# Rewriting the two self-attention layers of a two-layer perceiver: scores in 32-row strips, one masked copy, a new order of a tile

## Chip, cores and metric

One core of a Trainium2 chip. The metric is device microseconds of one execution, the median of three runs. TensorE is called PE, VectorE DVE, ScalarE ACT and GpSimd POOL, as in the profile; PEld is PE's loading of stationary operands.

## What is computed

The kernel runs a perceiver of depth two on x, 32 batches of 64 tokens with 256 features in fp32. Each depth has a cross-attention to 256 context tokens, a self-attention over the 64 tokens, and a mixture of experts with a router. The change is in the two self-attentions, here cut to what matters:

```
layer 0: z = layernorm(layernorm(x)) * gamma + beta
         q, k, v = heads of layernorm(x) @ W_qkv    (16 heads of 16 features)
         p = softmax(q k^T / sqrt(16)) per batch and head, 64 x 64
         x = x + z + (p v) @ W_proj + b_proj
layer 1: the same with Wq, Wk, Wv, Wo and their biases, one layernorm, x + attention,
         and a causal mask: key k is seen by query q only if k <= q
```

## The kernel before, in words

x is cut into 16 tiles of 128 rows, two batches each. All five engines run their own program, written out by hand; semaphores order them. A layer is a prologue, a loop over the tiles (software-pipelined: while the scores of tile t are made, the probabilities of tile t-1 are turned and multiplied by the values, and the output of tile t-2 is projected) and an epilogue. The four layers' programs (`cross`, `self`, `cross`, `self`, with routers and experts between) follow one another on each engine. No DMA is issued in the self layers; SP's queue does nothing for them.

One tile of `self_*` before the change (lines 647 to 1049):

- **PE** (`self_tensor`, L710): the scores of each of the two batches are 8 matmuls (L682). The stationary operand is a block-diagonal copy of the queries (`qbd`, two heads by 64 queries), the moving one the keys of both batches, 128 columns, so that half of each 128x128 result belongs to the other batch and is left unread. Then come the transposed y of tile t+1 (L651), its query and key projections (L657, L664), 8 transposes of the probabilities of tile t-1 (L688, each two heads of 64 keys), 8 products with the values (L697), which take block-diagonal probabilities `pT_blocks`, the output of t-2 (L706) and the values of t (L670). An fp32 matmul is two records in the trace, a transpose one.
- **DVE** (`self_vector`, L914): per batch the row maxima of the scores (L875) and the subtraction (L876); in the causal layer before these a multiplication of the scores by a 0/1 mask (L863). It also copies the upper half of the transposed probabilities (`high`, L889), evicts the context of t-1 (L898, L903), adds the output of t-2 to x (L912), normalises tile t+2 (L101, and L76 to L79 and L844 where there is a second norm), sums the exponentials (L883, L884), and takes the moments of x of tile t-2 (L76, L78, L79).
- **ACT** (`self_scalar`, L803): evicts transposed y, q, k, v, the lower half of the transposed probabilities (`low`, L799), and takes the exponentials of a whole tile (L794).
- **POOL** (`self_gpsimd`, L1018): writes `qbd` with 4 multiplications by a head mask (`spread`, L1000), multiplies the exponentials by the inverse sums (L1009), adds the bias (L989 to L993), takes the second norm's rstd (L977), and in the causal layer adds -10000 at masked places (L1015).

PSUM has 8 banks of 512 fp32 columns: four for the scores, one for the context, three in `ring` for everything else. The transposed probabilities go through `ring` (`T_SLOT`, L640), the two batches' contexts share a bank.

The cross layers already use a form that the change brings to the self layers: queries spread by head parity (`qm`, L573), scores in strips of 32 rows (L220), values 32 columns at a time (L249), context evicted in two halves (L474, L478).

```
for p in range(NP):                                         # L680, scores of one batch
    nc.tensor.matmul(m.scores[:, n * P:(n + 1) * P], m.qbd[:, c, p, :],
                     m.K[:, 0, p // PG, 0:P], start=True, stop=True)
```

Of the kernel before, what the change touches and what calls it, by code (L numbers as in the profile page):

```python
# [6 lines left out]
I32 = mybir.dt.int32  # L7
# [5 lines left out]
P = 128  # L13
D = 256
# [537 lines left out]
def cross_gpsimd(nc, pool, m, L, s):  # L552
# [74 lines left out]
    with pool.Fori(0, LOOP_TILES // 2) as i:  # L627
# [12 lines left out]
T_SLOT = [2, 0]  # L640
SELF = ["yT_in_psum", "yT_ready", "q_in_psum", "q_ready", "qbd_ready", "k_in_psum", "k_ready", "v_in_psum",
        "v_ready", "scores_in_psum", "scores_taken", "exp_done", "inv_ready", "probs_ready", "pT_in_psum",
        "pT_low_ready", "pT_high_ready", "context_in_psum", "context_ready", "out_in_psum", "bias_added",
        "context_chain", "sum_chain"]


def self_tensor(nc, pe, m, L, s):
    def transpose_y(t, c):
        pe.wait_ge(m.norm.y_ready, L.ys + t + 1)
        for d in range(DC):  # L650
            last = nc.tensor.transpose(m.ring[0][:, d * P:(d + 1) * P], m.y[:, c, d * P:(d + 1) * P], m.ident[:, :])  # L651
        last.then_inc(s.yT_in_psum, 1)

    def query(t, c):
        for g in range(DC):
            for d in range(DC):
                last = nc.tensor.matmul(m.ring[1][:, g * P:(g + 1) * P], L.wq[:, d, g * P:(g + 1) * P],  # L657
                                        m.yT[:, c, d, :], start=d == 0, stop=d == DC - 1)
        last.then_inc(s.q_in_psum, 1)

    def key(t, c):
        for g in range(DC):
            for d in range(DC):
                last = nc.tensor.matmul(m.ring[2][:, g * P:(g + 1) * P], L.wk[:, d, g * P:(g + 1) * P],  # L664
# [9 lines left out]
    def scores(t, c, first=False):  # L674

        pe.wait_ge(s.k_ready, L.first + t + 1)
        pe.wait_ge(s.qbd_ready, (L.first + t) * BT + c + 1)
        if not first:
            pe.wait_ge(s.scores_taken, (L.first + t) * BT + c - 1)
        for p in range(NP):  # L680
            n = c * NP + p
            last = nc.tensor.matmul(m.scores[:, n * P:(n + 1) * P], m.qbd[:, c, p, :],  # L682
                                    m.K[:, 0, p // PG, 0:P], start=True, stop=True)
        last.then_inc(s.scores_in_psum, 1)

    def turn(t, c, r):
        for j in range(PG):
            last = nc.tensor.transpose(m.ring[T_SLOT[r]][:, j * P:(j + 1) * P],  # L688
                                       m.probs[:, c, (r * PG + j) // 2, (j % 2) * P:(j % 2 + 1) * P], m.ident[:, :])
        last.then_inc(s.pT_in_psum, 1)  # L690

    def product(t, c, r):

        pe.wait_ge(s.pT_low_ready, 2 * (L.first + t) + r + 1)
        pe.wait_ge(s.pT_high_ready, 2 * (L.first + t) + r + 1)
        for j in range(PG):
            last = nc.tensor.matmul(m.context[32 * j:32 * j + 32, r * D:(r + 1) * D],  # L697
                                    m.V[:, c, 0, 32 * (r * PG + j):32 * (r * PG + j) + 32],
                                    m.pT_blocks[:, r, j, :, :], start=True, stop=True)
        if r == 1:  # L700
            last.then_inc(s.context_in_psum, 1)

    def output(t):
        pe.wait_ge(s.context_ready, L.first + t + 1)
        for g in range(DC):
            last = nc.tensor.matmul(m.ring[1][:, 0:D], m.contextT[:, 0, g, :], L.wo[:, g, :],  # L706
# [3 lines left out]
    def tile(t, c, stage=None):  # L710

        scores(t, 0, stage == 0)
        if stage not in (0, 1):
            output(t - 2)
        scores(t, 1, stage == 0)
        if stage != "last":
            if stage != 0:
                pe.wait_ge(s.v_ready, L.first + t)
            transpose_y(t + 1, 1 - c)
        if stage != 0:  # L720
            pe.wait_ge(s.probs_ready, L.first + t)
# [1201 lines left out]
```

## Time and profile before

| | us |
|---|---|
| median of 3 runs (1528.18 to 1535.66) | 1534.33 |
| the profiled execution, its time | 1533.62 |
| its span, first to last instruction | 1531.7 |
| PE, DVE, ACT, POOL busy in it | 1319.2, 1037.9, 646.8, 723.6 |
| first self layer, first transposed y (L651) to last addition to x (L912) | 337.69 to 533.64 |
| second self layer, likewise | 1104.86 to 1314.74 |

The span is that of the trace; the execution's own time holds 1.9 us more around it. Busy times are averages over stages with different limits, so a stage is read by itself: by its windows, and by the start of the same instruction one tile later, which gives the pitch of a tile. The last two lines of the table are the two stages that the change touches.

### The profile page before, as it was taken

To read this page: it belongs to the slowest core of one execution; us is meant where nothing else is said; L and a number is where in the kernel's file an instruction comes from. 1 tells how busy PE (TensorE), PEld (TensorE's weight loads), DVE (VectorE), ACT (ScalarE), POOL (GpSimd) and SP (SyncE) were. 2 spreads that over 40 slices of the span, in tenths; PEclk is the share of its full clock that TensorE was granted. 3 is DMA by queue.
4 is the path that set the end of the run, shared out by engine and by line. 5 is a ranking of instruction groups with operands and counts; after the bars stand their busy time and mean duration, and the time that the engine had idled before them with its cause. 6 is when DMAs were issued, how large, how long until landed. Compare 5 with 4: busy or idle time off the path is not lost.

```text
span 1531.7 us, 32893 instructions
## 1 busy us (share of the span) xinstructions
PE 1319.2 (86%) x10673; PEld 1063.6 (69%) x10673; DVE 1037.9 (68%) x3229; ACT 646.8 (42%) x1921; POOL 723.6 (47%) x750
## 2 busy tenths in 40 slices
PE   7599999979898789999989999999788888607997
PEld 5477777758777559999977777777576666205886
DVE  5488888777999743333358888888579999486311
ACT  4355656642433232222247777777533333201222
POOL 3355555548777400000046666666487777101332
PEclk9799999998999899999999999999999999756999
DMA  5510100010000000000001111111200000300553
GB/s 177 202 29 28 33 28 27 28 29 1 0 0 0 1 1 0 0 0 0 0 15 43 42 41 41 41 41 42 117 1 0 0 0 1 110 2 22 174 171 76
DMA packets 38426, 59.89 MB, mean 39 GB/s; under 512 B 5601, under 2 KB 34657, under 8 KB 35553
## 3 DMA queue, kind: packets, MB, share of 16 engines
q1 hardware_dynamic: 35296, 54.89, 10.7%
q0 software_dynamic: 3072, 4.26, 1.6%
q8 instruction: 33, 0.54, 0.2%
q14 instruction: 25, 0.20, 0.0%
HBM read 52.78 MB, written 6.36 MB: 39 GB/s over the span
## 4 chain that ended last, share of the span: by engine, by line
PE 50%; DVE 28%; issue 13%; ACT 3%; POOL 2%; DMA 2%; DVEq 1%; POOLq 0%; SPq 0%; ACTq 0%
PE ring L1203 7%; PE scores L1213 7%; PE ring L206 6%; PE ring L1499 4%; PE context L249 4%; PE ring L230 3%; PE scores L1510 3%; PE scores L220 3%; DVE sb_tile_max L875 2%; DVE sb_probs L445 2%; DVE sb_pT L467 2%; DVE sb_tile_sum L883 2%; DVE sb_neg_max L438 2%; DVE sb_pT_blocks L889 2%; DVE sb_y L101 2%
## 5 line engine op out<-in xcount | busy, mean ns | idle before, releaser
L589 POOL TENSOR_TENSOR sb_probs<-sb_probs,sb_inv_sum 128x512 f32<-128x512 f32 x256 | 264.8, 1050 | 182.7 <-DVE sb_inv_sum L454 181.3
L1257 DVE SCALAR_TENSOR_TENSOR sb_x<-scores,sb_combine,sb_x 128x256 f32 (+1 forms) x128 | 61.9, 483 | 140.6 <-PE scores L1213 139.4
L354 ACT ACTIVATE sb_probs<-sb_probs,sb_neg_max 128x256 f32<-128x256 f32 x256 | 127.2, 501 | 67.7 <-DVE sb_neg_max L449 67.7
L1000 POOL TENSOR_TENSOR sb_qbd<-sb_q,sb_head 128x512 f32<-128x512 f32 x128 | 143.7, 1151 | 18.5 <-ACT sb_q L774 18.5
L354 ACT ACTIVATE sb_probs<-scores,sb_neg_max 128x256 f32<-128x256 f32 x256 | 118.2, 473 | 56.3 <-DVE sb_neg_max L438 56.3
L230 PE MATMUL ring<-sb_shapes,sb_probs 128*128 128x128 f32 x1024 | 140.7, 280 | 0.4 <-ACT sb_q L331 0.2
L682 PE MATMUL scores<-sb_K,sb_qbd 128*128 128x128 f32 x1024 | 129.3, 282 | 11.3 <-POOL sb_qbd L1000 6.3
L682 PEld LDWEIGHTS scores<-sb_K,sb_qbd 128*128 128x128 f32 x1024 | 128.1, 198 | 15.5 <-issue 12.5
L1203 PEld LDWEIGHTS ring<-sb_yT_all,sb_w 128*128 128x128 f32 x1024 | 134.2, 192 | 6.5
L195 PE MATMUL ring<-sb_ctxT,sb_proj 128*128 128x256 f32 x512 | 125.1, 388 | 15.5 <-DMA sb_ctxT<-in_ctxT 15.5
L1203 PE MATMUL ring<-sb_yT_all,sb_w 128*128 (+1 forms) x1024 | 134.9, 275 | 0.0
L230 PEld LDWEIGHTS ring<-sb_shapes,sb_probs 128*128 128x128 f32 x1024 | 110.1, 141 | 34.6 <-issue 18.8
L1213 PE MATMUL scores<-sb_w,sb_hT 128*128 128x256 f32 x512 | 131.6, 380 | 1.3 <-DVE sb_x L1257 1.3
L206 PE MATMUL ring<-sb_proj,sb_ctxT 128*128 128x256 f32 x512 | 123.8, 386 | 0.0
L1235 ACT ACTIVATE sb_hT<-ring 128x256 f32<-128x256 f32 x128 | 48.9, 383 | 173.5 <-PE ring L1203 173.4
L249 PE MATMUL context<-sb_pT,sb_V 128*32 128x128 f32 x2048 | 82.9, 280 | 43.1 <-ACT sb_pT L359 27.9
L195 PEld LDWEIGHTS ring<-sb_ctxT,sb_proj 128*128 128x128 f32 x512 | 94.5, 195 | 27.3 <-DMA sb_ctxT<-in_ctxT 16.0
L567 POOL TENSOR_TENSOR sb_x<-sb_x,sb_rows 128x256 f32 (+1 forms) x32 | 23.5, 735 | 189.8 <-DVE sb_y L101 189.8
L249 PEld LDWEIGHTS context<-sb_pT,sb_V 128*32 128x32 f32 x2048 | 48.4, 109 | 89.4 <-ACT sb_pT L359 39.9
L445 DVE CUSTOM_DVE_ANT_0 sb_probs<-scores,sb_add_mask 128x256 f32<-128x256 f32 x256 | 97.7, 418 | 8.5 <-issue 8.5
L206 PEld LDWEIGHTS ring<-sb_proj,sb_ctxT 128*128 128x128 f32 x512 | 94.1, 194 | 10.6
L359 ACT ACTIVATE sb_pT<-ring 128x512 f32<-128x512 f32 x160 | 87.9, 588 | 29.7 <-PE ring L230 29.7
(188 smaller groups left out, 2708.1 us busy)
## 6 DMA issues: line engine op xcount, KB each, us to landing
sb_ctxT<-in_ctxT SPq DMA_DIRECT2D x64, 256.0 KB, 2.7
sb_w<-in_mix_w SPq DMA_DIRECT2D x16, 1024.0 KB, 6.9
sb_w<-in_mix_w SPq DMA_DIRECT2D x2, 2048.0 KB, 16.4
sb_pad<-in_pad SPq DMA_DIRECT2D x32, 128.0 KB, 3.1
sb_proj<-in_proj SPq DMA_DIRECT2D x3, 1024.0 KB, 7.1
out_x<-sb_x SPq DMA_DIRECT2D x1, 2048.0 KB, 7.5
sb_x<-in_x SPq DMA_DIRECT2D x1, 1920.0 KB, 11.7
sb_b<-in_mix_b SPq DMA_DIRECT2D x1, 1024.0 KB, 20.6
```

Of the source, the lines that this page charges most:

```text
L195: last = nc.tensor.matmul(proj[:, g * S2:(g + 1) * S2], L.wk[:, d, g * P:(g + 1) * P], m.ctxT[:, c, d, :], start=d == 0, stop=d == DC - 1)
L206: last = nc.tensor.matmul(proj[:, k * D:(k + 1) * D], m.ctxT[:, c, d, k * P:(k + 1) * P], L.wv[:, d, :], start=d == 0, stop=d == DC - 1)
L230: last = nc.tensor.transpose(m.ring[r % 2][:, n * P:(n + 1) * P], m.probs[:, c, 2 * r + j, k * P:(k + 1) * P], m.ident[:, :])
L249: last = nc.tensor.matmul(m.context[32 * i:32 * i + 32, half * P:(half + 1) * P], m.V[:, c, k, 32 * p:32 * p + 32], m.pT[:, n // 2, n % 2, ...
L354: nc.scalar.activation(m.probs[:, c, n, :], source, ACT.Exp, bias=m.neg_max[:, c, n:n + 1], accum_out=m.row_sum[:, c, n:n + 1]).then_inc(s ...
L359: nc.scalar.activation(m.pT[:, r, :, :, :], m.ring[r % 2][:, :], ACT.Identity).then_inc(s.pT_scalar, 1)
L445: nc.vector.tensor_tensor_reduce(out=m.probs[:, c, n, :], in0=m.scores[:, n * S2:(n + 1) * S2], in1=m.add_mask[:, c, :], scale=1.0, scalar ...
L589: nc.gpsimd.tensor_tensor(rows, rows, bc(m.inv_sum[:, c, 2 * j:2 * j + 2, None], [P, 2, S2]), ALU.mult).then_inc(s.probs_ready, 1)
L682: last = nc.tensor.matmul(m.scores[:, n * P:(n + 1) * P], m.qbd[:, c, p, :], m.K[:, 0, p // PG, 0:P], start=True, stop=True)
L1000: last = nc.gpsimd.tensor_tensor(m.qbd[:, c, g * PG:(g + 1) * PG, :].rearrange("p j (a q) -> p (j a) q", a=2), bc(q, [P, H // DC, S]), bc( ...
L1203: last = nc.tensor.matmul(m.ring[e % 2][:, f * P:(f + 1) * P], m.w1[:, e, d, f * P:(f + 1) * P], m.yT_all[:, bass.ts(t * DC + d, P)], star ...
L1213: last = nc.tensor.matmul(m.scores[:, (e % 4) * 512:(e % 4) * 512 + D], m.hT[:, e % 2, f, :], m.w2[:, e, f, :], start=f == 0, stop=f == DC ...
```

## The change

PE takes a tile's scores as 16 matmuls whose stationary operand is 32 rows of `qm` and whose moving operand is the same 32 rows of that batch's own keys, 64 columns. The transposed probabilities go into score banks 0 and 1 once DVE has read the scores. The products take 64 rows (one batch) by 32 columns of the values, and each batch has a context bank of its own. ACT evicts both halves of the transposed probabilities, so `low`, `high` and `pT_blocks` go, with the memset that cleared the latter at the start. DVE takes maxima and subtraction of both batches at once. In the causal layer POOL fills the probabilities' tile with -10000 and DVE copies the allowed scores over it (`copy_predicated`); the multiplication and the addition of the mask go. POOL's spread is 2 multiplications in place of 4. In the order of a tile, PE does query, key and value of the next tile between scores and transposes; DVE evicts the context of t-2 and adds the output of t-3 ahead of the shift of t; both norms and biases are two tiles ahead in both layers.

```
 # PE
+        for g in range(DC):
+            for c in range(BT):
+                for j in range(BANKS):
+                    rows, at = slice(32 * j, 32 * j + 32), j * 512 + (g * BT + c) * S
+                    last = nc.tensor.matmul(m.scores[:, at:at + S], m.qm[rows, par, c, g, :],
+                                            m.K[rows, par, g, c * S:(c + 1) * S], start=True, stop=True)
...
+    def turn(t, c, half):
+        for i in range(4):
+            n = 4 * half + i
+            last = nc.tensor.transpose(m.scores[:, n * P:(n + 1) * P],
+                                       m.probs[:, c, n // 2, (n % 2) * P:(n % 2 + 1) * P], m.ident[:, :])
...
+    def product(t, par, half):
+
+        for i in range(4):
+            n = 4 * half + i
+            p = pair_of(n)
+            for c in range(BT):
+                rows = slice(S * c, S * c + S)
+                last = nc.tensor.matmul(contexts[c][32 * i:32 * i + 32, half * P:(half + 1) * P],
+                                        m.V[rows, par, 0, 32 * p:32 * p + 32], m.pT[rows, half, i // 2, i % 2, :],
+                                        start=True, stop=True)
...
+        scores(t, c)
         if stage != "last":
             pe.wait_ge(s.yT_ready, L.first + t + 2)
+            if not isinstance(t, int) or t >= 3:
+                pe.wait_ge(s.x_done, t - 2)
             query(t + 1, 1 - c)
+            key(t + 1, 1 - c)
+        value(t, c)
+        products = not isinstance(t, int) or t >= 1
+        if products:
+            pe.wait_ge(s.probs_ready, L.first + t)
+            pe.wait_ge(s.scores_taken, L.first + t + 1)
+            turn(t - 1, 1 - c, 0)
             turn(t - 1, 1 - c, 1)
...
+            output(t - 2, c, work)
+        following = stage not in ("last", "last but one")
+        if following:
+            pe.wait_ge(s.v_ready, L.first + t + 1)
+            pe.wait_ge(m.norm.y_ready, L.ys + t + 3)
+        for d in range(DC):
+            if products:
+                pe.wait_ge(s.pT_ready, 2 * (L.first + t) + d - 1)
+            if following:
+                last = turn_y(c, spare, d)
+                if d == 1:
+                    last.then_inc(s.yT_in_psum, 1)
+            if products:
+                product(t - 1, 1 - c, d)
 # ACT: a tile
+        if stage not in ("last", "first"):
+            yT(t + 1, 1 - c, m.ring[1])
+        if stage != "last":
+            query(t + 1)
+            key(t + 1, 1 - c)
+        if not L.causal:
+            exps(t, c)
+        value(t, c)
+        if not isinstance(t, int) or t >= 1:
+            turned(t - 1, 0)
+            turned(t - 1, 1)
+        if L.causal:
+            exps(t, c)
 # DVE
+    def keep_causal(t, c):
+
+        dve.wait_ge(s.filled, t + 1)
+        nc.vector.memset(m.carrier[:, 0:1], 0.0)
+        nc.vector.copy_predicated(self_probs(m, c), bc(m.allowed[:, None, None, :], [P, BANKS, 4, S]),
+                                  self_scores(m)).then_inc(s.scores_taken, 1)
...
+        link(nc.vector.tensor_reduce(m.tile_max[:, :, :], source, AX_X, ALU.max))
+        nc.vector.tensor_tensor(self_probs(m, c), source, bc(m.tile_max[:, :, :, None], [P, BANKS, 4, S]),
                                 ALU.subtract).then_inc(s.shifted if L.causal else s.scores_taken, 1)
...
+        for c, bank in enumerate((m.context, m.ring[2])):
+            for g in range(DC):
+                part = nc.vector.tensor_scalar(m.halves[:, g, c, :], bank[:, g * P:g * P + S], m.even_head[:, :],
+                                               L.bv[:, g:g + 1], ALU.mult, ALU.add)
...
     def tile(t, c, stage=None):
+        late = stage in ("last", "last but one")
+        if not isinstance(t, int) or t >= 3:
+            output(t - 3, m.ring[0])
+        if not isinstance(t, int) or t >= 2:
+            context(t - 2, c)
+        shift(t, c)
+        if not late:
             norm(t + 2, c)
         sums(t, c)
+        if not late:
             norm_out(t + 2, c)
+        if not isinstance(t, int) or t >= 3:
+            stats(t - 3)
 # POOL
         for c in range(BT):
+            if c == 1 and L.causal and (not isinstance(t, int) or t >= 2):
+                pool.wait_ge(s.pT_in_psum, 2 * (L.first + t - 1))
+            last = nc.gpsimd.tensor_tensor(
+                m.qm[:, par, c, :, :].rearrange("p g (a q) -> p g a q", a=2),
+                bc(m.q[:, :, None, c * S:(c + 1) * S], [P, DC, 2, S]),
+                bc(m.head_pair[:, None, :, None], [P, DC, 2, S]), ALU.mult)
+        last.then_inc(s.qm_ready, 1)
+
+    def fill(t, c):
+
+        if L.causal:
+            nc.gpsimd.memset(m.probs[:, c, 0:PG, :], NEG_CAUSAL).then_inc(s.filled, 1)
...
         if stage != "last":
+            spread(t + 1, 1 - c)
         if stage not in ("last", "last but one"):
             rstd(t + 2)
+        if stage != "last":
+            fill(t + 1, 1 - c)
         normalise(t, c)
+        if stage not in ("last", "last but one"):
             bias(t + 2, c)
 # start of DVE's program
-            nc.vector.memset(m.pT_blocks[:, :, :, :, :], 0.0)
+            nc.vector.tensor_copy(m.allowed[:, :], m.causal)
```

The rows of the output weights and the value biases of both self layers are put in the order of the new context (`turned`) on the host.

## Rows read from the trace of the kernel before

**Rows 1.** Windows: busy us (x instructions) of PE, PEld, DVE, ACT, POOL; clock; DMA

```profile
400.00:411.00 11.00, 9.97 (x84) 8.40 (x83) 10.05 (x26) 4.02 (x9) 8.63 (x10) 1.00 0.00 0
1179.00:1191.00 12.00, 10.16 (x82) 8.19 (x81) 11.52 (x22) 4.02 (x9) 9.30 (x9) 1.00 0.00 0
521.00:534.00 13.00, 8.14 (x39) 4.90 (x37) 8.89 (x26) 1.91 (x4) 2.57 (x2) 0.63 0.00 0
```

**Rows 2.** Timeline of PE, both self layers: start, us, what [idle before]

```profile
411.15 1.95 PE L682 MATMUL scores<-sb_K,sb_qbd 128*128 128x128 f32 x16
422.20 1.95 PE L682 MATMUL scores<-sb_K,sb_qbd 128*128 128x128 f32 x16
...
1191.51 1.95 PE L682 MATMUL scores<-sb_K,sb_qbd 128*128 128x128 f32 x16
1203.88 1.95 PE L682 MATMUL scores<-sb_K,sb_qbd 128*128 128x128 f32 x16
```

**Rows 3.** Timeline of DVE, first self layer

```profile
409.68 0.20 DVE L79 TENSOR_TENSOR sb_z_moments<-sb_mean_var,sb_zero_eps 128x2 f32<-128x2 f32 x1
410.32 0.73 DVE L898 TENSOR_SCALAR sb_halves<-context,sb_shapes,sb_cols 128x128 f32<-128x128 f32 x2 [0.44 <-PE context L697]
414.08 1.07 DVE L79 TENSOR_TENSOR sb_moments<-sb_mean_var,sb_zero_eps 128x2 f32 x1
418.16 1.30 DVE L889 COPY sb_pT_blocks<-ring 64x512 f32<-64x512 f32 x2
```

**Rows 4.** Timeline of DVE, second self layer

```profile
1191.48 1.13 DVE L101 TENSOR_SCALAR sb_y<-sb_x,sb_moments,sb_rstd 128x256 f32 x1
1192.64 0.73 DVE L898 TENSOR_SCALAR sb_halves<-context,sb_shapes,sb_cols 128x128 f32<-128x128 f32 x2
```

**Rows 5.** Lines by form, DVE: count, busy us, mean ns of one, idle before

```profile
L889 DVE COPY sb_pT_blocks<-ring 64x512 f32<-64x512 f32 x64 | 43.1, 693 | 2.2 <-PE ring L688 0.4
L883 DVE TENSOR_REDUCE sb_tile_sum<-sb_probs 128x16 f32<-128x1024 f32 x32 | 38.7, 1209 | 0.1
L474 DVE TENSOR_SCALAR sb_half<-context,sb_shapes,sb_cols 128x64 f32<-128x64 f32 x128 | 37.8, 336 | 13.0 <-PE context L249 13.0
L876 DVE TENSOR_TENSOR sb_probs<-sb_probs,sb_tile_max 128x512 f32<-128x512 f32 x32 | 32.2, 1007 | 1.1
L898 DVE TENSOR_SCALAR sb_halves<-context,sb_shapes,sb_cols 128x128 f32<-128x128 f32 x64 | 23.3, 406 | 11.7 <-PE context L697 11.1
L876 DVE TENSOR_TENSOR sb_probs<-scores,sb_tile_max 128x512 f32<-128x512 f32 x32 | 22.1, 692 | 1.1
L875 DVE TENSOR_REDUCE sb_tile_max<-scores 128x8 f32<-128x512 f32 x32 | 21.8, 680 | 5.9 <-PE scores L682 5.9
L863 DVE TENSOR_TENSOR sb_probs<-scores,sb_shapes 128x512 f32<-128x512 f32 x32 | 21.7, 678 | 10.6 <-PE scores L682 10.6
L1803 DVE MEMSET sb_pT_blocks<- 128x2048 f32 x1 | 1.8, 1765 | 0.4 <-issue 0.4
```

**Rows 6.** The source line L794, ACT: count, ns min/median/max, first and last start

```profile
L794 ACT ACTIVATE sb_probs<-sb_probs x32: 1051/1056/1058, 351.5 to 1301.2; 128x1024 f32<-128x1024 f32 x32
```

**Rows 7.** Lines by form, POOL

```profile
L1000 POOL TENSOR_TENSOR sb_qbd<-sb_q,sb_head 128x512 f32<-128x512 f32 x128 | 143.7, 1151 | 18.5 <-ACT sb_q L774 18.5
L1009 POOL TENSOR_TENSOR sb_probs<-sb_probs,sb_tile_inv 128x1024 f32<-128x1024 f32 x32 | 61.3, 1916 | 52.6 <-DVE sb_tile_inv L884 52.6
L573 POOL TENSOR_TENSOR sb_qbd<-sb_q,sb_shapes 128x256 f32<-128x256 f32 x64 | 38.0, 613 | 4.7 <-ACT sb_q L331 4.7
```

**Rows 8.** Timeline of PE and PEld in the first cross layer

```profile
104.84 0.64 PE L249 MATMUL context<-sb_pT,sb_V 128*32 128x128 f32 x16
106.65 1.15 PE L220 MATMUL scores<-sb_K,sb_qbd 32*128 32x256 f32 x16
...
106.64 0.74 PEld L220 LDWEIGHTS scores<-sb_K,sb_qbd 32*128 32x128 f32 x16 [0.33 <-issue]
```

**Rows 9.** Timeline of PE, first tile of the first self layer

```profile
343.64 5.44 PE L682 MATMUL scores<-sb_K,sb_qbd 128*128 128x128 f32 x32 [2.98 <-POOL sb_qbd L1000]
```

More of the change, by code:

```diff
@@ L669, in value, with scores @@
         for d in range(DC):
-            last = nc.tensor.matmul(m.ring[0][:, 0:D], m.yT[:, c, d, :], L.wv[:, d, :],
+            last = nc.tensor.matmul(spare[:, 0:D], m.yT[:, c, d, :], L.wv[:, d, :],
                                     start=d == 0, stop=d == DC - 1)
         last.then_inc(s.v_in_psum, 1)
-    def scores(t, c, first=False):
+    def scores(t, par):
         pe.wait_ge(s.k_ready, L.first + t + 1)
[L677 to L683, printed above, removed]
-        last.then_inc(s.scores_in_psum, 1)
@@ L686, in turn @@
[L686 to L689, printed above, removed]
-        last.then_inc(s.pT_in_psum, 1)
[L692 to L700, printed above, removed]
+        pe.wait_ge(s.qm_ready, L.first + t + 1)
@@ L746, in self_tensor @@
     key(0, 0)
-    tile(0, 0, 0)
-    tile(1, 1, 1)
-    with pe.Fori(1, NT // 2 - 1) as i:
+    tile(0, 0)
+    tile(1, 1)
+    tile(2, 0)
+    tile(3, 1)
+    with pe.Fori(2, NT // 2 - 1) as i:
+        for c in range(2):
+            tile(i * 2 + c, c)
+    tile(NT - 2, 0, "last but one")
+    tile(NT - 1, 1, "last")
+    pe.wait_ge(s.x_done, NT - 2)
+    output(NT - 2, 0, work)
+    pe.wait_ge(s.probs_ready, L.first + NT)
+    turn(NT - 1, 1, 0)
+    turn(NT - 1, 1, 1)
+    for half in range(2):
+        pe.wait_ge(s.pT_ready, 2 * (L.first + NT) + half - 1)
+        product(NT - 1, 1, half)
@@ L951, in self_vector @@
     norm(1, 1)
-    if not L.normed:
-        norm_out(1, 1)
-    tile(0, 0, 0)
-    tile(1, 1, 1)
-    with dve.Fori(1, NT // 2 - 1) as i:
+    norm_out(1, 1)
+    tile(0, 0)
+    tile(1, 1)
+    tile(2, 0)
+    tile(3, 1)
+    with dve.Fori(2, NT // 2 - 1) as i:
         for c in range(2):
@@ L960, in self_vector @@
     tile(NT - 1, 1, "last")
-    output(NT - 2)
+    output(NT - 3, m.ring[0])
+    stats(NT - 3)
+    context(NT - 2, 0)
+    output(NT - 2, m.ring[0])
     stats(NT - 2)
@@ L964, in self_vector @@
     start_vector(nc, dve, m, following)
-    high(NT - 1, 0)
-    high(NT - 1, 1)
-    context(NT - 1)
-    output(NT - 1)
+    context(NT - 1, 1)
+    output(NT - 1, m.ring[1])
     stats(NT - 1)
@@ L1040, in self_gpsimd @@
         rstd_gpsimd(nc, pool, m, L.stats_before, 2, NT)
-        spread(0)
+        spread(0, 0)
     bias(0, 0)
-    if not L.causal:
-        bias(1, 1)
-    with pool.Fori(0, NT // 2 - 1) as i:
+    bias(1, 1)
+    tile(0, 0)
+    tile(1, 1)
+    with pool.Fori(1, NT // 2 - 1) as i:
         for c in range(2):
```

291 lines of the change are left out of this document (95 added, 196 removed).

## The prediction

> **What bounds the kernel now.** I read the page's slices first, to see which stretches the two self layers are, then the windows of one tile of each, then the timelines of PE and DVE over two tiles, and last the prices of the operations by line and form. A tile of the first layer starts its first scores at 411.15 and the next at 422.20, so its pitch is 11.05 us; in the second it is 1203.88 - 1191.51 = 12.37 us [rows 2]. In a window of a tile DVE is busy 10.05 of 11 us and PE 9.97; in the second layer DVE is busy 11.52 of 12 and PE 10.16, at a clock of 1.00 in both [rows 1]. ACT has 4 us and is no limit, POOL 8.6 to 9.3. So DVE is the full engine, in the causal layer entirely, and PE is close behind in the first. In the first layer DVE waits once per tile, 0.44 us for the context [rows 3]. I therefore count what the change does to DVE's list of a tile, and then ask whether PE, POOL or a wait closes a longer loop.
>
> **DVE, first layer, per tile.** Two copies of the upper half go: 1.30 us as they stand together [rows 3]. The wait of 0.44 for the context goes, because DVE now takes the context of t-2, which PE finishes most of a tile earlier. Maxima and subtraction of two batches (2 x 0.68 + 2 x 0.69 = 2.74) become one of each over 1024 elements; an operation of that size, the sum of the exponentials, takes 1.21, so 2.42, or 0.32 less [rows 5]. The context costs more: four multiplications over 64 columns at 0.336 for two over 128 at 0.406, so 1.34 - 0.81 = 0.53 more; the second step stays two operations of the same size. Sum: -1.30 - 0.44 - 0.32 + 0.53 = -1.53, a pitch of 9.5. What I leave as it is: the moments operation, two columns wide, takes 0.20 after the second norm and 1.07 after x, where it falls into POOL's multiplication by the inverse sums [rows 3, 7]; the new order puts it there again. Should it escape, 0.87 per tile more is gained, and that is the lower end of the range.
>
> **DVE, causal layer, per tile.** The copies go: 2 x 0.693 = 1.39. Two multiplications by the mask (2 x 0.678) become one masked copy. No row shows such an operation. One pass over 1024 elements is 1.21, and nothing in the trace passes fp32 from PSUM faster; two passes would be 2.42. I take 1.21, as it reads one tensor and one mask like the multiplication it replaces: -0.15. Maxima: 2 x 0.68 to 1.21, -0.15. The subtraction here reads two SBUF operands and its mean is 1.007, against 0.692 from PSUM [rows 5]: it is held by POOL, which runs its spread of four multiplications (1.15 each) beside it [rows 7]. After the change the spread is two of 0.61, the second held back until the transposes of t-1 are done, which PE starts once the masked copy has ended and which take about as long as DVE's maxima; so the subtraction can be free, 1.21 for 2.01 (-0.80), or start just behind that second half and lose up to 0.61. I take the free one, and keep 0.61 for the range. Context +0.53. The normalisation y is held by POOL too (1.13, next start after 1.16) [rows 4]; it will be short, but then DVE waits for the exponentials, which take 1.06 after the subtraction [rows 6] and now come last on ACT; before, the context lay between them. y and that wait together are some 1.15, so no gain. Sum: -1.39 - 0.15 - 0.15 - 0.80 + 0.53 = -1.96, a pitch of 10.4.
>
> POOL's fill is new. Its price lies between DVE's memset, 1.765 for 2048 columns, so 0.88, and POOL's multiplication over 1024, 1.92 [rows 5, 7]. It comes behind the second half of the spread, while DVE subtracts and normalises; the wait of DVE for it is met a tile ahead, so it costs nothing by itself unless it holds y, where the wait for the exponentials covers 0.6. Whether it holds the subtraction is not in the trace, since every POOL operation there reads a tensor: below nothing it can't go, above it is 0.9 to 1.9 in a tile where it starts first; it stands behind the spread, so I take nothing. The Trainium skill, SBUF — State Buffer, Who interferes with whom, says that a DVE operation with two SBUF inputs contends with a GpSimd one that reads SBUF and not with one that only writes; by it too the fill costs the subtraction nothing, and no run here shows that yet.
>
> **PE.** Scores: 2 x 16 records now, 1.95 us each, so 0.12 a record at most and 3.9 for both [rows 2]; since the end of each group overlaps what follows I count 3.6. After, 32 records of a 32-row strip. The cross layer does 16 of these with 256 columns in 1.15 and loads their weights in 0.74 [rows 8]: a pace between 0.74/16 and 1.15/16 us, and with 64 columns it can't be more. So 1.5 to 2.3; I take 1.7. The products become 32 records where the cross layer does 16 in 0.64, so at most 1.28 for 16 records in two groups now. Projections, transposes and outputs stay. PE's list is 9.97 - 3.6 + 1.7 = 8.1 us, under DVE's 9.5 and 10.4. The added wait of PE for the scores' reading holds the transposes and, queued behind them, the output of t-2, the products of t-1 and the next scores. Query, key and value stand ahead of it. At 0.12 for 128 columns, query, key and value (16 records of 128, 4 of 256) are 2.9, the 8 transposes 1.0 and the output (4 of 256) 1.0. From the subtraction's end that queue is 1.0 + 1.0 + 1.3 (products) + 1.7 (scores) = 5 us; DVE needs its own 9.5 - 2.4 = 7.1 for the rest of its tile before it asks for the next scores, and 5 before it asks for that context. So the loop through PE is shorter than DVE's list. PE's new wait for x of t-3 is met when DVE begins its tile; it idles there instead.
>
> **Edges.** Between tile 2 and tile 15 lie 13 pitches: 13 x 1.53 = 19.9 and 13 x 1.96 = 25.5, together 45.4 us. Head: the first scores wait 2.98 us for POOL's spread [rows 9]; four operations become two of 0.61, about 2.9 less for each of the first two tiles in each layer, less what biases moved ahead of the second spread cost (three operations in the first layer): I take 4 and 5, bounds 0 and 7. Tail: without the two copies ahead of the last sums, but with the output of tile 14 ahead of the last transposes: 2 and 2.5, bounds -3 and 6. The memset of 1.77 at the start goes [rows 5]; it stands ahead of the constants that release all engines, but these must have landed: 0.5, bounds 0 and 1.8. Sum of the edges 14. No DMA or queue of SP is touched.
>
> **The sum.** 45.4 + 14 = 59.4. The profiled execution took 1533.6, 0.7 under the median of the runs, so 1474.
>
> **Rivals.**
> - **PE becomes the bound.** If 64-column strips don't overlap and go at the pace of the full-array scores now, 32 x 0.11 = 3.6 us, and changing between strips, full array and 64x32 tiles costs 0.8 a tile, PE's list is 10.8. The first layer then gains 0.25 a tile, the second 1.57: 13 x 1.82 = 24, with 10 at the edges 1500. For it: PE is within 0.1 us of DVE now in the first layer. Against: the strips of the cross layer [rows 8].
> - **The clock falls: slower than before.** PE will idle 1.4 us in a tile of 9.5 and 2.3 in one of 10.4, in pieces, where it idles some 1.0 to 1.8 now at a clock of 1.00. At the end of the first layer, PE busy 8.14 of 13 us, the granted clock is 0.63 [rows 1]. If that were the level between 1.2 and 2.4 GHz in the loop, PE's list is 8.1 / 0.63 = 12.9: 13 x (1.85 + 0.53) = 31 us slower, 14 back at the edges, 1551. It decides once the mean clock is under 0.7. The Trainium skill, TensorE: Matmul & The Clock Gate, Part 4, says that transposes do not count as PE work for the clock as matmuls do; ten of a tile's instructions are transposes, and the strips' matmuls get shorter. The windows with the same transposes at 1.00 speak against it.
> - **Collisions and a dear copy.** Masked copy of two passes and the subtraction behind the spread: 13 x (1.21 + 0.61) = 24, so 1498. Faster still, and inside the range.
> - **The rewrite moves nothing**, because some wait I haven't seen keeps both pitches within 0.3 us: 1526 to 1534. The lists above speak against it.
>
> **Chances.** Forecast with its bounds 0.64, collisions and dear copy 0.14, PE 0.12, clock 0.06, nothing moved 0.04. The range from 1452 (the moments escape POOL, 2 x 13 x 0.87 = 23) to 1502 takes in the first three, save their fringes. A measurement of this kernel tells 0.5%, 7.7 us, from no change. Faster 0.90, same 0.04, slower 0.06.
>
> **What would show it.** Right: pitches of 9.5 and 10.4; the scores of a tile in under 2.3 us; DVE without a wait in the first layer and one wait of about 0.6 for the exponentials in the second; the masked copy at 1.2; the clock at 1.00. Wrong: DVE waiting for scores or context (PE bounds), a masked copy near 2.4, a subtraction near 1.8, or a clock below 0.9 in the loop.

## The result, and the profile after

The changed kernel takes 1474.92 us (median of 4, 1474.16 to 1476.56) against 1534.29 in the same series, a ratio of 0.9622 with a 95% interval of 0.9595 to 0.9649. The forecast was 1474. The profiled execution took 1476.56, its span is 1474.8, 56.9 less than before. The sum came out; its two largest terms did not, in opposite directions, so that it came out so closely is luck.

DVE's additions to x of tile 0, of tile 13 and (after the change) of the last tile close the ledger (timeline of DVE: start, us, what, idle before; before, then after):

```profile
371.33 0.41 DVE L912 TENSOR_TENSOR sb_x<-ring,sb_x 128x256 f32 x1
515.75 0.41 DVE L912 TENSOR_TENSOR sb_x<-ring,sb_x 128x256 f32<-128x256 f32 x1
...
1134.90 0.42 DVE L912 TENSOR_TENSOR sb_x<-ring,sb_x 128x256 f32 x1
1295.83 0.41 DVE L912 TENSOR_TENSOR sb_x<-ring,sb_x 128x256 f32<-128x256 f32 x1
```

```profile
369.47 0.42 DVE L924 TENSOR_TENSOR sb_x<-ring,sb_x 128x256 f32<-128x256 f32 x1
487.94 0.41 DVE L924 TENSOR_TENSOR sb_x<-ring,sb_x 128x256 f32<-128x256 f32 x1
498.54 0.42 DVE L924 TENSOR_TENSOR sb_x<-ring,sb_x 128x256 f32<-128x256 f32 x1 [1.29 <-PE ring L721]
...
1099.57 0.36 DVE L924 TENSOR_TENSOR sb_x<-ring,sb_x 128x256 f32<-128x256 f32 x1
1245.87 0.41 DVE L924 TENSOR_TENSOR sb_x<-ring,sb_x 128x256 f32<-128x256 f32 x1
1257.56 0.42 DVE L924 TENSOR_TENSOR sb_x<-ring,sb_x 128x256 f32<-128x256 f32 x1 [1.86 <-PE ring L721]
```

And the start of each layer after, PE's first transposed y:

```profile
337.99 0.38 PE L660 MATMUL ring<-sb_shapes,sb_y 128*128 128x128 f32 x2
1071.33 0.38 PE L660 MATMUL ring<-sb_shapes,sb_y 128*128 128x128 f32 x2
```

The first layer now spans 337.99 to 498.96 and the causal one 1071.33 to 1257.98. In us:

| | before | after | difference | predicted |
|---|---|---|---|---|
| first layer, tile 0 to 13 | 144.42 | 118.47 | -25.95 | -19.9 |
| first layer, edges | 51.53 | 42.50 | -9.03 | -6 |
| causal layer, tile 0 to 13 | 160.93 | 146.30 | -14.63 | -25.5 |
| causal layer, edges | 48.95 | 40.35 | -8.60 | -7.5 |
| start of the kernel, stretch between, end | | | +1.31 | -0.5 |

The rows that answer to [rows 1] are windows: busy us (x instructions) of PE, PEld, DVE, ACT and POOL, the granted clock, DMA. The first is of the first layer, the others of the causal one:

```profile
392.00:404.00 12.00, 9.66 (x128) 7.58 (x128) 11.44 (x33) 6.13 (x13) 6.71 (x9) 1.00 0.01 1
1143.00:1155.00 12.00, 9.79 (x98) 8.27 (x98) 9.29 (x20) 3.93 (x9) 5.14 (x6) 0.72 0.00 0
1155.00:1167.00 12.00, 8.69 (x98) 7.19 (x98) 10.91 (x20) 3.94 (x9) 5.90 (x6) 0.86 0.00 0
```

In the first layer DVE is full and the clock 1.00, as forecast. In the causal layer, where DVE was busy 11.52 of 12 us [rows 1], it is not, and the granted clock is 0.72 and 0.86: part of the stretch at 1.2 GHz, part at 2.4.

One tile of the first layer after, timeline of DVE, against [rows 3]:

```profile
396.89 0.41 DVE L924 TENSOR_TENSOR sb_x<-ring,sb_x 128x256 f32 x1
...
398.86 1.21 DVE L894 TENSOR_REDUCE sb_tile_max<-scores 128x16 f32<-128x1024 f32 x1
400.11 1.22 DVE L895 TENSOR_TENSOR sb_probs<-scores,sb_tile_max 128x1024 f32<-128x1024 f32 x1
401.25 0.40 DVE L101 TENSOR_SCALAR sb_y<-sb_x,sb_moments,sb_rstd 128x256 f32 x1
...
404.94 1.07 DVE L79 TENSOR_TENSOR sb_moments<-sb_mean_var,sb_zero_eps 128x2 f32 x1
405.93 0.41 DVE L924 TENSOR_TENSOR sb_x<-ring,sb_x 128x256 f32 x1
```

The pitch is 405.93 - 396.89 = 9.04 and DVE waits for nothing.

One tile of the causal layer after: DVE, then PE, then ACT:

```profile
1143.95 0.41 DVE L924 TENSOR_TENSOR sb_x<-ring,sb_x 128x256 f32 x1
...
1145.94 1.29 DVE L883 COPY_PREDICATED sb_probs<-sb_allowed,scores 128x1024 f32<-128x1024 int32 x1
...
1148.52 1.23 DVE L895 TENSOR_TENSOR sb_probs<-sb_probs,sb_tile_max 128x1024 f32<-128x1024 f32 x1
1149.66 0.70 DVE L101 TENSOR_SCALAR sb_y<-sb_x,sb_moments,sb_rstd 128x256 f32 x1
1152.75 1.22 DVE L902 TENSOR_REDUCE sb_tile_sum<-sb_probs 128x16 f32<-128x1024 f32 x1 [2.39 <-ACT sb_probs L818]
...
1156.18 0.41 DVE L924 TENSOR_TENSOR sb_x<-ring,sb_x 128x256 f32 x1
```

```profile
397.35 1.16 PE L670 MATMUL ring<-sb_yT,sb_proj 128*128 128x128 f32 x8 [0.50 <-DVE sb_x L924]
...
399.24 1.03 PE L682 MATMUL ring<-sb_proj,sb_yT 128*128 128x256 f32 x4
...
404.51 1.12 PE L694 MATMUL scores<-sb_K,sb_qbd 32*128 32x64 f32 x32
...
1144.42 2.07 PE L670 MATMUL ring<-sb_yT,sb_proj 128*128 128x128 f32 x8 [2.39 <-DVE sb_x L924]
1146.29 1.91 PE L676 MATMUL ring<-sb_yT,sb_proj 128*128 128x128 f32 x8
1147.99 1.91 PE L682 MATMUL ring<-sb_proj,sb_yT 128*128 128x256 f32 x4
1149.70 1.39 PE L701 MATMUL scores<-sb_shapes,sb_probs 128*128 128x128 f32 x8
```

```profile
1150.69 1.09 ACT L823 ACTIVATE sb_pT<-scores 128x512 f32<-128x512 f32 x2 [0.37 <-PE scores L701]
1151.66 1.06 ACT L818 ACTIVATE sb_probs<-sb_probs 128x1024 f32<-128x1024 f32 x1
```

(The first three rows of PE are of the first layer, for comparison: query, key and value take from 397.35 to 400.27 there.) The window of query, key and value in that tile:

```profile
1144.40:1149.70 5.30, 5.28 (x21) 4.82 (x21) 5.20 (x11) 1.14 (x4) 1.06 (x2) 0.50 0.00 0
```

Read as a chain: PE idles 2.39 us until the addition to x of t-3, which starts at 1143.95, is done; it then does query, key and value at a granted clock of 0.50, 1.2 GHz, 5.3 us for the 2.9 that they take at 1.00; only then come the transposes; ACT has the copies of the transposes ahead of the exponentials in the causal layer, so these end at 1152.72, three us after DVE's subtraction; DVE waits 2.39 for them. This tile's pitch is 12.23; the twelve from tile 1 to 13 have a mean of 11.33 (1109.87 to 1245.87), where the list of DVE said 10.4.

So two theories. **The clock**: the idle ahead of the query lowers the granted clock, and the slow projections make the exponentials late. **The order**: the loop from x through query, transposes and ACT's copies to the exponentials is too long at any clock, and the low clock only follows from it.

### The profile page after: what moved, and what is told of

Its sections match the earlier page's. It is cut to its first block, busy times and chain, and to the rows that moved or that the text cites. A ratio compares the mean times of both kernels' runs of the same rounds, so it can differ in the third digit from the quotient of the medians.

```text
span 1474.8 us, 33512 instructions
## 1 busy us (share of the span) xinstructions
PE 1244.3 (84%) x11185; PEld 1000.0 (68%) x11185; DVE 976.7 (66%) x3165; ACT 641.4 (43%) x1921; POOL 609.0 (41%) x670
## 4 chain that ended last, share of the span: by engine, by line
PE 53%; DVE 24%; issue 12%; ACT 5%; DMA 3%; POOL 2%; DVEq 1%; POOLq 0%; SPq 0%; ACTq 0%
PE ring L1196 8%; PE scores L1206 7%; PE ring L206 6%; PE ring L1492 4%; PE context L249 4%; PE ring L230 4%; PE scores L1503 4%; PE scores L220 3%; DVE sb_tile_sum L902 2%; DVE sb_probs L445 2%; DVE sb_pT L467 2%; DMA sb_ctxT<-in_ctxT 2%; DVE sb_neg_max L438 2%; PE ring L670 2%; PE ring L258 2%
## 5 line engine op out<-in xcount | busy, mean ns | idle before, releaser
L438 DVE TENSOR_REDUCE sb_neg_max<-scores 128x2 f32<-128x512 f32 x128 | 84.5, 682 | 23.1 <-PE scores L220 23.1
L1206 PEld LDWEIGHTS scores<-sb_w,sb_hT 128*128 128x128 f32 x512 | 87.6, 191 | 8.1 <-ACT sb_hT L1228 1.5
L799 ACT ACTIVATE sb_q<-ring,sb_cols 128x128 f32<-128x128 f32 x64 | 20.0, 364 | 155.1 <-PE ring L676 155.1
```

What stands on the lines that cost most here:

```text
L438: nc.vector.tensor_reduce(m.neg_max[:, c, 2 * j:2 * j + 2], bank, AX_X, ALU.max, negate=True).then_inc(s.max_ready, 1)
L1206: last = nc.tensor.matmul(m.scores[:, (e % 4) * 512:(e % 4) * 512 + D], m.hT[:, e % 2, f, :], m.w2[:, e, f, :], start=f == 0, stop=f == DC ...
```

## The experiments

Pitches are means of the twelve from tile 1 to 13 of the causal layer, worked out from the starts of the additions to x; the clock is the granted one from 1105 to 1195 us, which lies in that layer in all kernels. Both are of one execution of each kernel, the profiled one. Each ratio is to the times of before that were taken in the same series, so versions are compared by their ratios.

| | median us | ratio to before (interval) | pitch | clock |
|---|---|---|---|---|
| the change | 1474.9 | 0.9622 (0.9595 to 0.9649) | 11.33 | 0.79 |
| e1, large filler | 1480.7 | 0.9659 (0.9628 to 0.9691) | 11.06 | 0.96 |
| e2, exponentials first | 1463.5 | 0.9560 (0.9527 to 0.9593) | 10.35 | 0.81 |
| e3, value first | 1467.6 | 0.9579 (0.9550 to 0.9609) | 10.35 | 0.96 |
| e5, small filler | 1464.8 | 0.9540 (0.9524 to 0.9556) | 10.36 | 1.00 |
| e8, e2 with the mask added | 1464.4 | 0.9536 (0.9520 to 0.9552) | 10.26 | 0.82 |
| e4, statistics early | 1438.6 | 0.9392 (0.9362 to 0.9422) | 9.11 | 0.87 |
| e6, e2 and e4 | 1441.8 | 0.9390 (0.9375 to 0.9406) | 9.21 | 0.87 |
| e7, e2, e3 and e4 | 1449.6 | 0.9437 (0.9421 to 0.9452) | 9.61 | 0.87 |
| e9, e4 with fillers | 1438.9 | 0.9383 (0.9363 to 0.9403) | 8.94 | 1.00 |
| e10, e4, mask added, filler | 1430.0 | 0.9322 (0.9305 to 0.9339) | 8.46 | 0.98 |
| e11, e6, mask added, filler | 1440.7 | 0.9397 (0.9377 to 0.9417) | 9.13 | 1.00 |
| e12, e4, mask added | 1432.3 | 0.9340 (0.9319 to 0.9362) | 8.67 | 0.96 |

### Filling PE's gap: e1 and e5

```
 # PE, tile(t): e1; e5 has the two matmuls once, without the loop over r
+            if L.causal:
+                for r in range(4):
+                    for d in range(DC):
+                        nc.tensor.matmul(spare[:, D:2 * D], m.yT[:, 1 - c, d, :], L.wv[:, d, :],
+                                         start=d == 0, stop=d == DC - 1)
             pe.wait_ge(s.x_done, t - 2)
             query(t + 1, 1 - c)
```

> Adds PE work and nothing else: in the causal layer the value projection is issued four more times into an unused half of its bank, just before PE waits for x of t-3 (the stretch of up to 2.39 us in which PE idles). Eight matmuls of 256 columns are 0.9 to 1.9 us per tile. Theory (the clock): PE's idle stretch lowers the granted clock, query, key and value then take 5.7 us for 3.0, and the exponentials come late. With the stretch filled the clock in the loop goes from 0.72 to 0.86 back to 0.95 or more, query and key end 1 to 2.5 us earlier after x, the pitch of the causal layer falls from 11.4 to 10.3 to 10.6 us and the whole to 1461 to 1466. Rival (the loop x, query, transposes, ACT's copies, exponentials, sums sets the pitch whatever the clock): clock may rise, pitch stays at 11.2 to 11.6 and the whole at 1473 to 1479; if the filler is in the way it is longer still. First layer 160.97 us, unchanged, in both.

> The filler of the first experiment cut from four repeats, which measured 3.72 us at the full clock and made PE the bound, to one, 0.93 us (1.9 at the half clock), which fits into the 2.39 us that PE idles ahead of the query. The first experiment showed clock 1.00 and a pitch of 10.7 to 10.9 with 3.7 us of work added. Theory (the clock is what stretches the causal layer of the changed kernel, and PE's work that needs x is otherwise short enough): clock 0.95 or more, pitch 10.3 to 10.5, the floor that two other orders reach, whole 1461 to 1466. Rival (the order alone; the clock falls only because the pitch is long): clock stays at 0.72 to 0.9, pitch 11.2 to 11.6, whole 1473 to 1478.

Windows of 1105 to 1195 us, of the change and of e5:

```profile
1105.00:1195.00 90.00, 70.28 (x772) 59.24 (x773) 77.03 (x153) 29.49 (x69) 41.53 (x40) 0.79 0.00 0
```

```profile
1105.00:1195.00 90.00, 72.45 (x902) 54.41 (x900) 82.75 (x164) 35.09 (x81) 52.49 (x45) 1.00 0.00 0
```

Groups of PE by line in the same stretch (count, busy us, mean ns of one, idle before), of the change, of e1 and of e5:

```profile
L670 PE MATMUL ring<-sb_yT,sb_proj 128*128 128x128 f32 x64 | 15.1, 409 | 16.9 <-DVE sb_x L924 16.9
```

```profile
L733 PE MATMUL ring<-sb_proj,sb_yT 128*128 128x256 f32 x128 | 32.4, 410 | 0.0
L670 PE MATMUL ring<-sb_yT,sb_proj 128*128 128x128 f32 x64 | 8.4, 275 | 0.0
```

```profile
L732 PE MATMUL ring<-sb_proj,sb_yT 128*128 128x256 f32 x36 | 10.2, 406 | 0.0
L670 PE MATMUL ring<-sb_yT,sb_proj 128*128 128x128 f32 x65 | 9.6, 290 | 6.5 <-DVE sb_x L928 6.5
```

e1's filler was mis-sized: its 8 matmuls are 16 records, as a fp32 matmul is two, and took 3.7 us at the full clock, not the 0.9 to 1.9 that was expected. The clock did come back to 0.96 and the query's records fell from 409 to 275 ns, but PE had become the bound (no idle left ahead of the query), tile 0 came 10 us later (740.4 us behind that of the first layer for 730.1), and the whole was no faster (1480.7; the two intervals overlap). It settled only that the work restores the clock. e5 settles the rest: it adds 0.93 us of useless work per tile and takes nothing away, the clock goes from 0.79 to 1.00, the pitch from 11.33 to 10.36 (from 1111.67 to 1235.94 in twelve tiles), and the whole is faster by 0.8% (the intervals of the two ratios don't meet). By the order alone this could not be.

### Other orders: e2 and e3

```
 # e2, ACT, tile(t), causal layer
+        exps(t, c)
         value(t, c)
         turned(t - 1, 0)
         turned(t - 1, 1)
-        if L.causal:
-            exps(t, c)
```

```
 # e3, PE, tile(t), causal layer
+            value(t, c)
             pe.wait_ge(s.x_done, t - 2)
             query(t + 1, 1 - c)
             key(t + 1, 1 - c)
-        value(t, c)
```

> ACT's order in the causal layer: the exponentials before the value and the copies of the transposes, as the first layer has it. Theory (the clock) by itself: DVE's wait for the exponentials falls from 0.8 to 2.4 us to about 0.65, the pitch to the list of DVE, 10.3 to 10.5, because slow projections no longer lie ahead of the exponentials; PE still idles ahead of the query, so the clock stays under 0.9, and the whole is 1461 to 1464. Rival (ACT's order alone is the cause, the clock only follows from the long pitch): the same pitch, and the clock comes back to 0.95 or more. Third (POOL's spread and normalisation limit): pitch stays at 11.4, whole 1473 to 1477.

> PE's order in the causal layer: value ahead of the wait for x of t-3, then query and key; nothing added or taken away. 0.9 us (1.9 at the half clock) of PE's work goes from behind x to ahead of it. Theory (the clock): idle ahead of the query 2.4 to 1.4, transposes 1 to 2 us earlier after x, pitch 10.4 to 10.8, clock 0.9 or more, whole 1462 to 1468. Rival (the length of the loop through x at any clock): pitch falls by the 0.9 us of the moved work at most, 10.5 to 10.9, clock unchanged at 0.72 to 0.86, whole 1464 to 1470. Third (ACT's copies of query and key set the wait): no change, 1473 to 1477.

Both reach 10.35, the same floor as e5, with and without the clock. By the whole e2 is faster than the change; the interval of e3 overlaps with the change's, so its gain rests on the pitch of the one execution. In e2 PE's gap has only moved: in every second tile it lies no longer ahead of the query but ahead of the next transposed y and the products, where PE now waits for ACT's copies (timeline of PE in e2):

```profile
1139.24 1.16 PE L670 MATMUL ring<-sb_yT,sb_proj 128*128 128x128 f32 x8 [0.72 <-DVE sb_x L921]
1146.48 0.33 PE L660 MATMUL ring<-sb_shapes,sb_y 128*128 128x128 f32 x1 [2.34 <-ACT sb_pT L823]
```

and the clock stays at 0.81, but slow projections no longer lie ahead of the exponentials. In e3 PE idles as long in all, in pieces of 0.6 to 1.2 us, and the clock is 0.96. So the rival of the order was wrong in saying that the clock only follows (e2's expectation of 0.95 by that rival failed), and right in that the order is what hands the clock on to DVE. The causal layer's excess over its list needs both: projections at 1.2 GHz, and exponentials queued behind them. Cutting either gives the whole 1.0 us per tile.

### The moments, e4, and the copy with its fill, e8

```
 # e4, DVE, tile(t), both layers
+        stats(t - 3)
         sums(t, c)
         norm_out(t + 2, c)
-        stats(t - 3)
```

```
 # e8, on e2: DVE, keep_causal; POOL's fill and the wait inside its spread are dropped
-        dve.wait_ge(s.filled, t + 1)
-        nc.vector.memset(m.carrier[:, 0:1], 0.0)
-        nc.vector.copy_predicated(self_probs(m, c), bc(m.allowed[...]), self_scores(m))...
+        nc.vector.tensor_tensor(self_probs(m, c), self_scores(m), bc(m.causal_add[...]), ALU.add)...
```

> DVE's order in both layers: the statistics of x of t-3 ahead of the sums of the exponentials, where they stood behind. Tests the term 'the moments fall into POOL's multiplication by the inverse sums'. Theory: the moments operation takes 0.20 instead of 1.07 and 1.29 there; the first layer's DVE has no wait, so its pitch falls from 9.04 to 8.1 to 8.3; in the causal layer the 0.8 us of statistics fill DVE's wait for the exponentials, so the pitch falls from 11.4 by up to 1.9, to 9.5 to 10.4. Whole 1440 to 1452. Rival for the first layer (PE or POOL is as close behind as DVE): pitch 8.7 to 9.0, and a new wait of DVE for the scores shows. Rival for the moments (it is the multiplication by a broadcast operand, or the small operation itself, that is long, not POOL): it stays at 1.07 and the first layer at 161 us.

> On the version with the exponentials first (1463.5): the masked copy and POOL's fill taken away; DVE adds the causal mask to the scores instead (the same result: the exponential of a masked score is 0 either way), and POOL's second half of the spread no longer waits for the transposes. Prices the fill, its wait and the masked copy together. Theory (fill and wait are off the path, and the masked copy costs one pass as any other): the addition takes 1.20 to 1.25 for 1.29, pitch 10.25 to 10.35 for 10.35, whole 1461 to 1464; the normalisation y may fall from 0.70 to 0.41, which the wait for the exponentials takes up. Rival (the fill or the held spread stands in DVE's way, as POOL's other operations do): pitch 9.8 to 10.1, whole 1456 to 1460. Rival (an addition that reads a mask beside POOL's reading of two operands is held by it): it takes 1.6 or more, pitch 10.7, whole 1467.

Timeline of DVE in e4, first layer:

```profile
404.83 0.59 DVE L101 TENSOR_SCALAR sb_y<-sb_x,sb_moments,sb_rstd 128x256 f32 x1
...
407.01 0.16 DVE L79 TENSOR_TENSOR sb_moments<-sb_mean_var,sb_zero_eps 128x2 f32 x1
...
409.14 0.42 DVE L924 TENSOR_TENSOR sb_x<-ring,sb_x 128x256 f32 x1 [0.29 <-issue]
```

The moments operation takes 0.16 where POOL's multiplication by the inverse sums is not beside it: it was held, not long. The first layer's pitch is 8.5 to 8.7 and not 8.2, since y now lies beside POOL's spread (0.59 and, in the next tile, 0.77 for 0.40) and 0.29 is lost at issue. DVE still waits for no scores, so it alone bounds that layer. In the causal layer the pitch falls by 2.2 us, to 9.11, more than the 1.9 expected at most: from 1105 to 1195 us the moments operation takes 0.20 on average for 1.29, and DVE's wait for the exponentials is 0.3 us a tile for 1.3. e4 is faster than the change by 2.4%.

e8 moves the pitch by 0.09: the addition takes 1.21 for the copy's 1.29, and POOL's fill and the held spread were in nobody's way at that pitch. What y saves (0.56 on average for 0.70) goes into the wait for the exponentials.

### Towards a faster version: e6, e7, e9 to e12

e6 joins e2 and e4, e7 adds e3. e9 puts 0.93 us of repeated value work into e4 ahead of PE's wait for y and 0.47 ahead of the wait for x; e10 has e4 with the mask added and the first of these fillers, e11 the same on e6, e12 is e10 without filler.

```
 # the filler of e9 to e11, PE, tile(t), behind the wait for v
+            if L.causal:
+                for d in range(DC):
+                    nc.tensor.matmul(spare[:, D:2 * D], m.yT[:, c, d, :], L.wv[:, d, :],
+                                     start=d == 0, stop=d == DC - 1)
             pe.wait_ge(m.norm.y_ready, L.ys + t + 3)
```

> Both orders together: exponentials first on ACT in the causal layer, statistics of x ahead of the sums on DVE in both. By DVE's list: in the causal layer the 0.50 us of wait for the exponentials is filled by 0.78 of statistics, and the 1.92 us behind the sums go: 10.35 - 1.92 + 0.28 = 8.7. First layer as with the statistics alone, 8.6. Whole 1427 to 1433. Rival (PE at the half clock has 9 us or more of work and becomes the bound at such a pitch): causal layer 9.0 to 9.4, DVE waits for scores or context, whole 1434 to 1440.

> The same with value ahead of the wait for x as well (causal layer). If PE at the half clock is the bound of the causal layer: clock up to 0.95 or more and pitch 8.7 to 8.9, whole 1427 to 1432, and faster than without it by 3 to 8 us. If DVE's list is the bound without it already: no difference, within 2 us.

> On the version with the statistics early (1438.6): PE's two gaps of the causal layer filled, 0.93 us of repeated value work ahead of the wait for y (gap 1.19) and 0.47 ahead of the wait for x (gap 0.4 to 0.5). Theory (the clock is what still stretches the causal layer from 8.8 to 10.2 there): clock 0.95 or more, pitches 8.7 to 8.9 throughout, whole 1430 to 1435. Rival (PE has become the bound at such a pitch, so that added work is paid): pitch 9.2 or more, whole 1438 to 1450.

> The same with the filler ahead of y alone, and with the mask added by DVE in place of the masked copy and the fill. Theory: 0.09 per tile less than with the masked copy, pitch 8.6 to 8.8 where the clock is 1.00, whole 1429 to 1435. If 0.93 us in the one gap isn't enough for the clock: 0.8 to 0.9 and pitches between 8.7 and 10, whole 1436 to 1440.

> On the version with the exponentials first and the statistics early (1441.8): the same filler ahead of y, in the gap of 1.7 to 2.0 us that PE waits there for ACT's copies, and the mask added by DVE. Theory (there the exponentials moved PE's gap from ahead of the query to ahead of the products, and the clock falls for that one): clock 0.95 or more, pitch 8.5 to 8.7, whole 1426 to 1432. Rival (the filler delays the products): pitch 8.9 to 9.3, whole 1434 to 1440.

> The fastest version so far (1430.0: statistics early, mask added by DVE without POOL's fill, filler on PE ahead of y) without its filler. So mask and filler are told apart: with fillers alone and POOL's fill kept the clock was 1.00 and the whole 1438.9 all the same, because y took 0.88 us beside the fill. If the clock still stretches the causal layer once y is short: clock 0.8 to 0.95, pitches between 8.3 and 10, whole 1433 to 1440, and the filler is worth the difference. If POOL's fill was all that held it: pitches 8.3 to 8.8, whole 1428 to 1432, the same as with the filler.

e6 and e7 missed: e6's pitch of 9.21 is what its rival said, but PE still idles some 12 of the 90 us there, so PE's work is not the bound that the rival named. With the exponentials first, PE's gap lies ahead of the products, where it waits for ACT's copies, the clock is 0.87 and pitches go between 8.65 and 10.3; with value first as well they are longer still. What pays at 10.35 does not add up at 9. e11 brings the clock back but its filler stands behind a wait for the value, which ACT then evicts after the exponentials, and DVE waits 3.1 us in ten tiles for the context; besides, y and the subtraction lie beside POOL's spread there and take 0.70 and 1.31 for the 0.41 and 1.22 of e10.

e9 gave the clock, 1.00, but little of the time: its pitch is 8.94 for e4's 9.11, and the whole is the same. Groups of DVE and POOL by form, 1105 to 1195 us, of e9 and of e10:

```profile
L101 DVE TENSOR_SCALAR sb_y<-sb_x,sb_moments,sb_rstd 128x256 f32 x10 | 8.8, 881 | 0.0
L1000 POOL TENSOR_TENSOR sb_qbd<-sb_q,sb_shapes 128x256 f32<-128x256 f32 x20 | 23.0, 1152 | 14.7 <-ACT sb_q L805 8.6 <-PE scores L701 6.1
```

```profile
L101 DVE TENSOR_SCALAR sb_y<-sb_x,sb_moments,sb_rstd 128x256 f32 x9 | 3.7, 406 | 0.0
L994 POOL TENSOR_TENSOR sb_qbd<-sb_q,sb_shapes 128x256 f32<-128x256 f32 x20 | 11.8, 613 | 7.6 <-ACT sb_q L803 7.6
```

y takes 0.70 beside the held spread in e2 and e5 too, but there a wait of 0.50 for the exponentials follows it, which takes up a shorter y. At e9's pitch no such wait is left, and in two of the ten tiles POOL's fill holds y as well, 1.59 us. Without fill and wait (e10) y falls from 0.88 to 0.41 and the spread from 1.15 to 0.61, and the pitch is 8.46; the mask's addition gives 0.09 of that. e12 says how much of that is the filler's: 8.67 without it, 1432.3 against 1430.0, with intervals that overlap. The clock of e12 is 1.00 but for 1115 to 1130 us, where it is 0.77 and one tile takes 10.26, so the filler is worth that one tile here. e10 and e12 beat the change by 3.1 and 2.9% and before by 6.8 and 6.6%; e12 does so without work for the clock's sake.

## Why the prediction was right, step by step

- **What bounds.** Right in the first layer (DVE full, no wait) and for the causal layer's floor: three versions stop at 10.35, the forecast's 10.4. In the changed kernel itself DVE waits there. By its own signs the forecast was wrong in that layer: the clock is below 0.9, and DVE's waits for the exponentials are 0.8 to 2.4 us in most tiles, where one of about 0.6 was to show it right.
- **First layer, pitch 9.5.** It is 9.04. By starts, a tile before and after [rows 3]: copies -1.34 (forecast -1.30), the wait for the context -0.44 (as forecast), maxima and subtraction -0.37 (-0.32), context +0.34 (+0.53, since four operations of 64 columns follow each other faster than their durations add up), y with its norm's statistics -0.22 (not counted; y took 0.52 beside POOL and takes 0.40). Sum -2.03 for -1.53. The mis-sized term is the context; the missing one is y.
- **The moments.** Left where they were, rightly: 1.07 after. The price of 0.87 named for their escape is what e4 took out of the operation, 1.07 to 0.16.
- **Causal layer, pitch 10.4.** Masked copy 1.29 for 1.21, one pass; subtraction 1.23 in most tiles, and 1.59 to 1.62 in three where it starts just after the spread's first half has begun, not behind the second as feared; the fill 0.95 at no cost at a pitch of 10.35 (e8). From starts, [rows 4] and the tile around them against one of e2: copies -1.46 (forecast -1.39), masked copy +0.03 (-0.15), maxima -0.18 (-0.15), subtraction -0.83 (-0.80), context +0.37 (+0.53), together -2.07 for -1.96; so the floor of 10.4 came out with every term within 0.2. The step that failed is "y and that wait together are some 1.15, so no gain". They are 1.20 where ACT is free (e2: 0.70 and 0.50), but 3.1 in the tile shown. The forecast knew that "query, key and value stand ahead" of the transposes and counted them at 2.9; it had ACT's order ("now come last on ACT") and did not lay the two behind one another, nor price query, key and value at 1.2 GHz, where they take 5.3.
- **The clock.** The rival asked what PE's idle time would do. It forecast "in pieces"; in the causal layer it is one piece of 1.9 to 2.5 us ahead of the query in most tiles, because x of t-3 is added late. The mean of 0.79 stays above the 0.7 from which the rival turned the sign, and, together with ACT's order, it cost 12 x (11.33 - 10.36) = 12 us, not a loss against before.
- **PE.** Scores 1.12 for 1.7, the products of a tile some 0.9: no bound, as said. That rival falls.
- **Edges.** The edges of the two layers are 17.6 less for the forecast's 13.5, and 1.3 of that is lost again outside the layers, where 0.5 was to be gained. The first scores wait 2.23 us for the spread where they waited 2.98 [rows 9], not some 2.9 less, so that part of the heads was forecast too large, and other parts of the edges gave more; which, can't be read off, as an addition to x now comes a tile later in the pipeline. Of the memset's 1.77 only 0.20 came through: DVE's next step waits until 4.00 us for the constants, 1.93 us after its last memset, where it started at 4.20 before.

```profile
343.19 1.12 PE L694 MATMUL scores<-sb_K,sb_qbd 32*128 32x64 f32 x32 [2.23 <-POOL sb_qbd L994]
```

```profile
4.00 0.18 DVE L1804 TENSOR_SCALAR sb_cols<-sb_cols 128x20 f32<-128x20 f32 x1 [1.93 <-DMA sb_head<-in_shapes]
```

So 1474 was hit by luck: the first layer's 6 us and the edges' 4 more made up for 11 us that the causal layer did not give.

## What to carry to other kernels

A list of durations gives the floor of an engine; whether it is reached depends on what each engine has queued ahead of the operation that the floor waits for, and each of those queues is to be priced at both clocks of PE. When a change makes PE shorter than its partner, look where its idle time will gather: here pieces of up to 1.2 us left the clock at 0.96 to 1.00 in two versions (e3, e5) and one of 2.4 us did not (the change, e2); the length of a piece alone does not decide it, as from 1105 to 1195 us e4 and e7 had 0.87 with none above 1.5. A cheap filler is a test of that theory before it is a remedy.

## What the runs showed that was not expected

- **A pure write by POOL holds a one-input DVE operation.** Ahead of the causal layer of the changed kernel POOL's first fill runs with no other operation of POOL beside it, and y takes 0.94 us there, for the 0.41 that it takes where POOL does nothing (e10). Instructions of sb_y from 1066 to 1067.2 us (count, ns min/median/max, first to last start), then POOL's timeline:

```profile
L101 DVE TENSOR_SCALAR sb_y<-sb_x,sb_moments,sb_rstd x1: 944/944/944, 1066.4 to 1066.4; 128x256 f32<-128x256 f32 x1
```

```profile
1066.22 0.95 POOL L1003 MEMSET sb_probs<- 128x1024 f32 x1
```

  y starts at 1066.37 and so ends 0.14 behind the fill. In one tile of the loop y takes 1.59 us, where the second half of the spread and the fill follow each other. DVE, then POOL:

```profile
1128.17 1.59 DVE L101 TENSOR_SCALAR sb_y<-sb_x,sb_moments,sb_rstd 128x256 f32 x1
```

```profile
1128.05 0.68 POOL L994 TENSOR_TENSOR sb_qbd<-sb_q,sb_shapes 128x256 f32<-128x256 f32 x1 [0.88 <-PE scores L701]
1128.67 0.95 POOL L1003 MEMSET sb_probs<- 128x1024 f32 x1
```

  y ends at 1129.76, just behind the fill's end at 1129.62, and not behind the spread's at 1128.73. In four other tiles of that kernel with the same order it gets in between the two: it takes 0.70, ends some 0.15 behind the spread, and the fill takes 1.10 for 0.95. The Trainium skill, SBUF — State Buffer, Who interferes with whom, has it that DVE operations of this kind can take both pairs of ports, and that whoever comes first then blocks the other for a whole instruction. The trace agrees that the one waits for the other's end; that the first to come goes first it does not always show, since at 1128 us y had begun 0.5 us before the fill and the fill went ahead. Of the same section's other rule, on which the prediction drew (a subtraction with two SBUF inputs is not held by a POOL operation that only writes), no run here shows anything: fill and subtraction never lay beside each other.
- **Useless work makes a kernel faster**: 0.93 us of it per tile, for 0.8% of the whole (e5).
- **What costs the clock is not settled.** With the statistics early it fell to 0.87 although PE's single gaps were mostly 0.4 to 1.2 us, much like those of e3, which kept 0.96. Which of PE's work counts was not tried.
